# Attention pairs: q and k read in place, TensorE's program written out, the product with lambda on ScalarE

**Profiler page.** One profiled execution on the slowest core, in us unless ns is written; L12 is line 12 of the kernel. 1 busy time (PEld: TensorE's weight loads), 2 busy tenths in 40 slices (PEclk: granted clock), 3 DMA queues, 4 the chain that ended last, 5 costly groups with the idle time before them and its releaser, 6 DMA issues. The chain is left out here.

```text
span 1044.8 us, 20427 instructions
## 1 busy us (share of the span) xinstructions
PE 938.8 (90%) x8471; PEld 837.1 (80%) x8471; DVE 540.0 (52%) x912; ACT 276.9 (27%) x474; POOL 280.8 (27%) x198
## 2 busy tenths in 40 slices
PE   8989896679499999996896886999999999999997
PEld 6856564467389999995784886888999999999997
DVE  1657799256620211101401896256666766776764
ACT  0322230021112111110334773222222232222221
POOL 0026300000135544532000776132222422322320
PEclk9888998568599999998798896989899999999999
DMA  8000000000589999983000001102233233233211
GB/s 293 2 1 0 1 3 4 4 28 1 196 334 322 321 340 315 339 279 70 2 1 1 3 1 61 61 1 100 77 107 123 77 110 119 83 111 112 77 47 47
DMA packets 22790, 108.98 MB, mean 104 GB/s; under 512 B 4645, under 2 KB 12517, under 8 KB 17221
## 3 DMA queue, kind: packets, MB, share of 16 engines
q0 software_dynamic: 8736, 61.35, 17.1%
q1 hardware_dynamic: 13988, 46.69, 13.1%
HBM read 100.50 MB, written 7.52 MB: 103 GB/s over the span
## 5 line engine op out<-in xcount | busy, mean ns | idle before, releaser
L1491 PE MATMUL tail_ps<-hi,wqkv_hi 128*128 128x392 f32 (+1 forms) x408 | 107.8, 346 | 0.0
L1491 PE MATMUL tail_ps<-hi,wqkv_lo 128*128 128x392 f32 (+1 forms) x408 | 107.4, 345 | 0.0
L1491 PE MATMUL tail_ps<-lo,wqkv_hi 128*128 128x392 f32 (+1 forms) x408 | 107.2, 344 | 0.0
L1153 PE MATMUL moe_ps<-moe_xt,moe_wt_area 128*128 128x128 f32 x832 | 98.8, 278 | 0.0
L1153 PEld LDWEIGHTS moe_ps<-moe_xt,moe_wt_area 128*128 128x128 f32 x832 | 96.7, 195 | 0.1
L1242 DVE TENSOR_SCALAR moe_yb<-moe_ps,row_gates 128x256 f32<-128x256 f32 x26 | 12.6, 484 | 160.7 <-PE moe_ps L1165 160.7
L1165 PE MATMUL moe_ps<-moe_wt_area,moe_hid 128*128 128x256 f32 x416 | 93.9, 380 | 0.0
L1625 DVE TENSOR_TENSOR tail_hlo<-tail_oT,tail_hhi 128x784 fp32r<-128x784 f32 (+1 forms) x51 | 66.9, 1311 | 47.6 <-ACT tail_hhi L1563 47.6
L1414 POOL CAST wqkv_hi<-raw 128x1536 fp32r<-128x1536 f32 x17 | 27.1, 1594 | 226.6 <-PE tail_ps L1504 226.6
L1165 PEld LDWEIGHTS moe_ps<-moe_wt_area,moe_hid 128*128 128x128 f32 x416 | 77.3, 191 | 9.3
L1563 ACT ACTIVATE tail_hhi<-tail_oT 128x784 fp32r<-128x784 f32 (+1 forms) x51 | 44.1, 865 | 131.6 <-DVE tail_oT L1637 126.3
(11 more groups left out here) (329 smaller groups left out, 1684.1 us busy)
## 6 DMA issues: line engine op xcount, KB each, us to landing
raw<-in_moe SPq DMA_DIRECT2D x17, 768.0 KB, 4.2
tail_stream_area<-gate_rows SPq DMA_DIRECT2D x8, 1184.0 KB, 5.6
y<-gate_rows SPq DMA_DIRECT2D x8, 1184.0 KB, 5.7
x_rows<-raw SPq DMA_DIRECT2D x5, 256.0 KB, 2.2
moe_wt_area<-sums SPq DMA_DIRECT2D x5, 256.0 KB, 4.0
raw<-in_wqkv SPq DMA_DIRECT2D x1, 1024.0 KB, 5.3
r<-in_patches SPq DMA_DIRECT2D x2, 432.0 KB, 4.5
k<-in_patches SPq DMA_DIRECT2D x1, 864.0 KB, 5.9
```

Source lines behind the costliest of these rows:

```text
L1153: last = pe.matmul(pu[b % 2][j // 4][:, j % 4, :], up_at(wt[b % WB], k, j), xt[b % 2][:, k, :], start=(k == 0), stop=(k == KH - 1))
L1491: last = pe.matmul(pu[j][:, 0:w], up_at(wt[b], k, j), xt[:, k, at], start=(n == 0), stop=(n == 5))
```

**Old kernel.**

| what | value |
| --- | --- |
| time, median of 3 runs | 1048.09 us (1047.77 to 1051.82) |
| profiled execution: its own time / its span | 1046.63 us / 1044.8 us |
| busy over the whole span: TensorE, VectorE, ScalarE, GpSimd | 938.8, 540.0, 276.9, 280.8 us |
| stage of the pairs: first copy of q, last sum of squares begins | 567.18 us, 632.99 us |
| busy in 600 to 610 us: TensorE, VectorE, ScalarE, GpSimd | 9.12, 9.63, 8.66, 7.38 us |
| granted TensorE clock in 570 to 580, 580 to 590, 590 to 600 us | 0.50, 0.88, 1.00 |

**Reference program.**

```python
q = (x @ Wq).reshape(B, T, 2 * H, D).transpose(0, 2, 1, 3) * scaling
k = k.reshape(B, T, 2 * H, D).transpose(0, 2, 1, 3)
v = v.reshape(B, T, H, 2 * D).transpose(0, 2, 1, 3)
dots = jnp.einsum('bhqd,bhkd->bhqk', q, k)
attn_w = jax.nn.softmax(dots.astype(jnp.float32), axis=-1).astype(dots.dtype)
lam = lam1 - lam2 + LAMBDA_INIT
attn_w = attn_w.reshape(B, H, 2, T, T)
attn_w = attn_w[:, :, 0] - lam * attn_w[:, :, 1]
attn = jnp.einsum('bhqk,bhkd->bhqd', attn_w, v)
rms = jnp.sqrt(jnp.mean(attn * attn, axis=-1, keepdims=True))
attn = gamma * (attn / (rms + EPS))
```

**Patch.** TensorE reads q and k where `phase_qkv` left them, with 37 instead of 64 columns of weights for a score block; the copies `place_q` and their buffers go, with the clearing of their padding. The score banks are cleared once by VectorE before the first scores, so that the rows that no score fills hold zeros. TensorE's program is written out for all pairs instead of looping; the other engines keep `sweep`. The product of every second reciprocal with minus lambda moves from VectorE to ScalarE, behind the exponential in its list. `wT[1]` moves to the start of the freed area.

```diff
@@ -1801,9 +1801,9 @@
 
             @block.gpsimd
             def _(pool):
-                for t in c.q_pad + c.wts:
+                for t in c.wts:
                     pool.memset(t[:], 0.0).then_inc(zeroed, 1)
-                pool.wait_ge(zeroed, 4)
+                pool.wait_ge(zeroed, 2)
 
 
 def sweep(eng, stages):
@@ -1826,6 +1826,14 @@
             for lag, stage in stages:
                 stage(it * 2 + (first + u - lag), (u - lag) % 2)
     peeled(range(first + 2 * loops, PAIRS + max(lags)))
+
+
+def written_out(stages):
+
+    for t in range(PAIRS + max(lag for lag, stage in stages)):
+        for lag, stage in stages:
+            if 0 <= t - lag < PAIRS:
+                stage(t - lag, (t - lag) % 2)
 
 
 def phase_pairs(nc, c):
@@ -1847,24 +1855,23 @@
         score = pb("score", [P, G, 512])
         turned_w = pb("turned_w", [GT, 2, 512])
         o_ps = [pb(f"o{b}", [GT, 512]) for b in range(2)]
-        q_placed, scored, maxed, topped, exp_done = sem("q_placed"), sem("scored"), sem("maxed"), sem("topped"), sem("exp_done")
+        blank, scored, maxed, topped, exp_done = sem("blank"), sem("scored"), sem("maxed"), sem("topped"), sem("exp_done")
         den_steps, den_done, scaled, combined = sem("den_steps"), sem("den_done"), sem("scaled"), sem("combined")
         turned, wT_done, o_out, squared, ms_done = sem("turned"), sem("wT_done"), sem("o_out"), sem("squared"), sem("ms_done")
         by_bank = lambda ap: ap.rearrange("p (m g) t -> p m g t", g=G)
-        of_pair = lambda x, rows, t: x[rows, :, bass.ds(t * 2 * SEQ, 2 * SEQ)].rearrange("p m (b t) -> p m b t", b=2)
 
         with nc.Block() as block:
             @block.tensor
             def _(pe):
                 def scores(t, b):
-                    pe.wait_ge(q_placed, t + 1)
                     pe.wait_ge(topped, t + 1)
                     for m in range(4):
                         for img in range(2):
+                            tokens = slice((2 * t + img) * SEQ, (2 * t + img + 1) * SEQ)
                             for g in range(G):
                                 rows = slice(HD * g, HD * g + HD)
-                                last = pe.matmul(score[QP * img:QP * img + QP, g, m * SEQ:(m + 1) * SEQ],
-                                                 c.q_pad[b][rows, m, img, :], c.k_now[b][rows, m, img, :],
+                                last = pe.matmul(score[QP * img:QP * img + SEQ, g, m * SEQ:(m + 1) * SEQ],
+                                                 c.q[rows, m, tokens], c.k[rows, m, tokens],
                                                  start=True, stop=True, tile_position=(HD * g, QP * img))
                     last.then_inc(scored, 1)
 
@@ -1886,7 +1893,8 @@
                                          start=True, stop=True)
                     last.then_inc(o_out, 1)
 
-                sweep(pe, [(1, scores), (4, turn), (5, weigh_v)])
+                pe.wait_ge(blank, 1)
+                written_out([(1, scores), (4, turn), (5, weigh_v)])
 
             @block.scalar
             def _(act):
@@ -1894,16 +1902,14 @@
                 act.sem_inc(wT_done, 1)
                 act.sem_inc(squared, 2)
 
-                def place_q(t, b):
-
-                    wait_alone(c, act, scored, t + 1)
-                    act.activation(c.q_pad[b][:, :, :, 0:SEQ], of_pair(c.q, slice(0, P), t), ACT.Copy)
-                    act.activation(c.k_now[b][:, :, :, :], of_pair(c.k, slice(0, P), t), ACT.Copy).then_inc(q_placed, 1)
-
                 def exponentials(t, b):
                     act.wait_ge(topped, t + 2)
                     act.wait_ge(combined, t + 1)
                     act.activation(ex[b][:, :, :], dif[b][:, :, :], ACT.Exp, scale=HD ** -0.5).then_inc(exp_done, 1)
+
+                def negate(t, b):
+                    act.wait_ge(den_steps, t * 2 + 2)
+                    act.activation(den[b][:, 1::2], den[b][:, 1::2], ACT.Copy, scale=c.neg_lam[:, 0:1]).then_inc(den_done, 1)
 
                 def copy_turned(t, b):
                     act.wait_ge(turned, t + 3)
@@ -1918,10 +1924,11 @@
                     act.wait_ge(ms_done, t + 1)
                     act.activation(o_sq[b][:, :], o_ps[b][:, :], ACT.Square).then_inc(squared, 1)
 
-                sweep(act, [(0, place_q), (2, exponentials), (4, copy_turned), (5, copy_o)])
+                sweep(act, [(2, exponentials), (3, negate), (4, copy_turned), (5, copy_o)])
 
             @block.vector
             def _(dve):
+                dve.memset(score[:, :, 0:4 * SEQ], 0.0).then_inc(blank, 1)
                 dve.sem_inc(topped, 1)
                 dve.sem_inc(ms_done, 2)
 
@@ -1939,9 +1946,6 @@
                     dve.tensor_reduce(den[b][:, :], ex[b][:, :, :], AX.X, ALU.add).then_inc(den_steps, 1)
                     dve.wait_ge(den_steps, t * 2 + 1)
                     dve.reciprocal(den[b][:, :], den[b][:, :]).then_inc(den_steps, 1)
-                    dve.wait_ge(den_steps, t * 2 + 2)
-
-                    dve.tensor_scalar(den[b][:, 1::2], den[b][:, 1::2], c.neg_lam[:, 0:1], None, ALU.mult).then_inc(den_done, 1)
 
                 def mean_squares(t, b):
                     dve.wait_ge(squared, t + 3)
@@ -2055,11 +2059,7 @@
                 hb = lambda name, shape: heads.enter_context(nc.sbuf_tensor(f"at_{name}", shape, F32))
                 c.q, c.k, c.v = hb("q", [P, 4, TOK]), hb("k", [P, 4, TOK]), hb("v", [GT, PAIRS, 512])
 
-                pad, kept = 4 * 2 * QP, 4 * 2 * SEQ
-                placed = [c.raw_all[:, b * (pad + kept):(b + 1) * (pad + kept)] for b in range(2)]
-                c.q_pad = [x[:, 0:pad].rearrange("p (m b t) -> p m b t", m=4, b=2) for x in placed]
-                c.k_now = [x[:, pad:pad + kept].rearrange("p (m b t) -> p m b t", m=4, b=2) for x in placed]
-                c.spare = c.raw_all[:, 2 * (pad + kept):2 * RAW]
+                c.spare = c.raw_all[:, 0:HEADS * GT]
                 c.wts = [hb(f"wts{b}", [P, HEADS, GT]) for b in range(2)]
                 phase(phase_qkv)
                 phase(phase_pairs)
```

**After the run.** The kernel now needs 0.9% more time.

The changed kernel takes 1058.15 us (median of 8 runs, 1049.87 to 1062.72) against 1048.16 us for the kernel before, run beside it. The ratio is 1.009, with a 95% interval of 1.0057 to 1.0123: slower, by about 10 us.

What follows compares the result with a forecast made beforehand. VectorE bounds the pairs' stage before the change; after it, a ring does: 14 x 3.77 + 2.7 = 55.5 us against 50.49, 5.0 us longer, less about 0.1 at the start, giving 1053.0 us, range 1049.8 to 1057.0.

Steps and rivals of the forecast that it cites:

- term for the clock: TensorE in the stage of the pairs: a clock rising a little later, scores being shorter, could add one more microsecond.
- the ring: Stage of the pairs: combine, exponential, negation, combine close once per pair, 3.77 us; 55.5 against 50.49 us, 5.0 us longer.
- drops out of the bound: TensorE in the stage of the pairs: needing about 3.1 us a pair, it no longer bounds the pace.
- The start of the stage: Start of the pairs' stage: about 0.1 us less; TensorE waits for clearing the banks about as long as for placing copies.
- The program written out and q and k in place: TensorE's program and reads in the stage of the pairs: no loss; the written-out loop saves nothing.
- the other side: Stage of the pairs: if the exponential seldom waits for the combine, VectorE's 3.2 us a pair sets the pace, about 1045 us.

**Why the prediction was right in its direction and too small.**

The prediction was 1053.0 us, 4.9 us slower, with 1057.0 us as its upper bound; the kernel takes 1058.15 us, 10.0 us slower. The forecast had the direction, but gave its largest chance, 0.48, to a change of at most 0.5%, and 0.45 to the loss of over 0.5% that came. The first half of the loss was foreseen: on ScalarE the negation of pair t-1 stands behind the exponential of pair t, which waits for the combine of pair t-2, so that combine, exponential, negation and combine form a ring. The second half is TensorE's clock at its low level, and here the prediction failed: its term for the clock was at most one microsecond, and the clock costs 4.6 and 5.6 us of the stage in two pairs of traces. Of the 9.26 us by which the stage is longer the ring makes 5.27 us and the low clock 4.95 us, less 0.96 us gained at its start.

- **The ring.** Forecast 3.77 us a pair; measured 3.71 and 3.82 us in turn. Forecast 55.5 us from the first combine to the last; with the clock kept up by extra matmuls it is 55.76 us, against 50.49 us before: 5.3 us. Of the parts the negation takes 0.29 us where 0.22 was estimated, but in every second step the gaps around it are shorter (combine to exponential 0.03 instead of 0.09 us, negation to combine 0.07 instead of 0.13 us); that the sum comes out within 0.02 us is in part luck. Putting the negation ahead of the exponential, with every instruction kept, brings the kernel to 1043.6 us; putting the product back on VectorE brings it to 1042.55 us. The trace shows ScalarE starting the negation only behind the exponential, though the reciprocal that it needs had ended 0.97 us before (596.84 and 597.81 us). The Trainium skill, PSUM — Partial Sum Buffer, section "Engine vs sequencer instructions", says that ScalarE's queue is strictly first in, first out; this trace agrees.
- **The clock: the step that failed.** The prediction said that TensorE, needing about 3.1 us a pair, drops out of the bound, and that a clock that rises a little later, "since the scores are shorter", could add one more microsecond, which it left out of its sum. The 3.1 us hold at full clock only. At 1.2 GHz the turn takes 2.30 us instead of 1.29 and the product with v 2.22 instead of 1.22; with 0.94 us of scores that is 5.46 us a pair, more than the ring's 3.77, and in 585 to 590 us TensorE is busy 5.00 us of 5. ScalarE's copy and square of the output wait for the product, and in its order the next exponential and negation stand behind them: the product ends at 588.04 us, and copy, square, exponential, negation and combine start at 588.08, 588.57, 589.05, 589.64 and 590.01 us. The granted clock stays at 0.50 until about 591 us, 23 us from the stage's start, instead of 582 us, 17 us from it, and falls again near 632 us. The low clock's 4.95 us are 3.08 more between first and last combine (58.84 us against 55.76 with the extra matmuls) and 1.87 more behind the last (12.71 us against 10.84 before the change). Filling TensorE's waits with matmuls that nothing reads takes the stage from 80.14 to 75.54 us, and from 81.11 to 75.47 us in a second pair of traces, and the kernel from 1061.43 to 1055.55 us on one chip. The Trainium skill, TensorE: Matmul & The Clock Gate, section "What's actually happening", has it that the low level is the resting state and that activity releases it; the filled kernel agrees.
- **Why the clock rises late.** The shorter scores alone don't do it: with the product on VectorE, or with the negation ahead of the exponential, and the same short weights, the clock rises about 15 and 17 us after the stage's start. The ring alone doesn't either: with only the product moved and scores of 64 columns it rises after about 16 us. Only both together give the 23 us, in two traces. In the first 15 us of the stage TensorE is busy 6.85 and 6.93 us in the changed kernel's two traces, 7.30 us in the kernel before, and 7.40, 7.33 and 7.31 us in the other three. So the forecast's reason was half of it. Each of the other kernels has one trace, so this stays a reading and isn't proved.
- **The start of the stage.** Forecast 0.1 us less, on the ground that TensorE waits about equally long for the clearing of the banks as for the placing copies; measured 0.96 us less to the first combine. 0.35 us of it lie ahead of the first score (2.04 instead of 2.39 us) and 0.61 behind it, where two pairs' scores take 0.86 and 0.94 us at half clock instead of 1.20 and 1.19. This miss went the other way and hides part of what the clock costs.
- **The program written out and q and k in place.** Forecast as no loss; with the product on VectorE they give 1042.55 us, a ratio of 0.9963 to the kernel before (0.9936 to 0.999). The whole loss comes from the product's move behind the exponential.
- **VectorE at 3.2 us a pair, had the ring not closed.** Forecast as the other side's pace, and too fast: with the negation ahead of the exponential, VectorE free of the product, the pace is 3.36 us, no better than the 3.35 us with the product on it. From 592.88 to 623.05 us, nine pairs, VectorE is busy 27.73 us there, 3.08 us a pair. The rest is mostly a wait for ScalarE's square of the output, up to 0.4 us at a time, and in eight of ten pairs the negation starts 0.03 to 0.06 us behind VectorE's reciprocal. So by the rows VectorE's work with this wait in it sets the 3.36 us. No run took the wait away, so this is read from the rows and not shown.

One result stays partly open: the product moved to ScalarE in the kernel before, with the placing copies still there, takes 1066.01 us. Its trace shows the clock falling again and again, but no run kept the clock up there, so how the 16 us by which its stage is longer divide between ring and clock isn't measured. An estimate: the seven steps up to 605.08 us, about where the clock first falls, take 27.34 us, 3.91 us each; fourteen of them and a last one of 2.78 us make 57.5 us against 50.49, so about 7 us for the ring and 9 for the clock.

**What to carry to other kernels.**

Before an operation moves to an engine with time to spare, write down what stands ahead of it in that engine's order and what that waits for: 0.23 us of work taken off VectorE closed a ring that costs 0.4 us a pair, while the same operation one place earlier in the list costs nothing. Where a stage's pace gets slower, price TensorE's clock with it; here the idle time, together with the shorter scores, brought a second loss about as large as the first, and the sum over rows at full clock gave only half of the result. If the rows before show stretches at half clock, ask how a slower pace would lengthen them.

**What the runs showed of the hardware.**

TensorE's granted clock rose earlier and stayed up once the stage kept the engine busier: extra matmuls with no use (its busy time over the stage went from 58.30 us to 63.71 us in the second pair of traces) took the mean granted clock of the stage from 0.77 to 0.94 and made the stage 5.64 us shorter. An engine can be busy for 5.00 us of 5 at half clock, as in 585 to 590 us of the changed kernel, and look full when it is only slow: the busy share by itself doesn't tell the two apart, the clock beside it does. Nor does the busy share of a stretch by itself foretell the clock: the changed kernel stays at full clock behind 600 to 605 us with 3.57 of 5 us busy, while the kernel before with the product alone moved, busy 3.37 of 5 us in 595 to 600 us at full clock, falls to 0.50 from about 604 us, in the midst of steady work. No run here separates what decides between the two.
